# One ring of seven PSUM banks, a convolution folded into shifted projections, and a new order of steps

### Which function is being tuned?

```python
h = layernorm(x, ln1_w, ln1_b)                 # (8, 512, 128)
zxbcdt = h @ in_proj_w.T                       # z 256, xBC 384, dt 4 columns
xp = pad(xBC, 3 rows ahead)
conv = conv_b
for k in range(4):
    conv = conv + xp[:, k:k + L, :] * conv_w[:, k]
xBC = silu(conv)                               # xs 256, B 64, C 64 columns
...                                            # scan, gated norm, out_proj, MLP
q, k, v = x @ wq.T, x @ wk.T, x @ wv.T         # 16 heads of 8
probs = softmax(q @ k.T / sqrt(8))
...                                            # wo, 8 experts (all computed, top 2 weighed), layer 1
```

### Which lines change?

The banks 0 to 3 and 5 to 7 become one ring of seven that every use before the experts' second half takes in the order of ORDER, each waiting for the signal that the bank's last use left. The projection to xBC becomes four accumulated matmuls on the layer-normed input shifted by 0 to 3 tokens, each with the weight scaled by its tap; GpSimd makes the twelve scaled weights from a new table of 128 x 1536 floats loaded between the tables a and b. The convolution's VectorE and ScalarE steps go, and SiLU reads PSUM. From the second pair of heads on, q is copied out by ScalarE. WEAVE is new.

```diff
+Q_EARLY = 1
-PACK_A = dict(le=P, gt=P, blk=P, iota=E, winT=DIP, cw=3 * TAPS, cb=3, ...
+PACK_A = dict(le=P, gt=P, blk=P, iota=E, winT=DIP, cb=4, ...
+PACK_W = dict(cw=3 * TAPS * P)
-WEAVE = """kkkkkakkkaassxsssskskskkkxmkmkssmmxkkkskmmsmmxmmkmxmmsmxmmsmxmmsmamamamsamaamamsamsmxmmamaammsmaamammmaamasmaa
...
+WEAVE = """kkkkkkkkakaskkkaskkkxkkmmxxmmsmmmmsmmmxxkmmxmmmmssmmxxksssmmmmssmamamaskmmamasmamamaaammsaamsaammasammasmamaam
...
-    s = [("s", "dt")] + [("in", c) for c in range(3)] + [("s", "softplus"), ("s", "z")]
-    s += [("conv", c) for c in range(3)] + [("s", "rates"), ("s", "decays")]
+    s = [("s", "taps"), ("s", "dt")] + [("in", c) for c in range(3)] + [("s", "softplus"), ("s", "z")]
+    s += [("s", "rates"), ("s", "decays")]
+RING, NARROW = (3, 5, 6, 7, 0, 1, 2), (5, 6, 7)
-        turn_bank = lambda step: PS[TURN[step] % 2]
-        SCORE, O_BANK = (2, 3), 4
-        bank = lambda use: PS[5 + USE[use] % 3]
+        O_BANK = 4
+        ring, held, BANK, FREED = list(RING), dict(LEFT_BY_STAGE_A), {}, {}
+        for step in ORDER:
+            if step == ("gate", E):
+                ring = [b for b in ring if b in NARROW]
+            for name, signal, count in uses_of(step):
+                b = ring.pop(0)
+                ring.append(b)
+                BANK[name] = b
+                if b in held:
+                    FREED[name] = held[b]
+                held[b] = (signal, count)
+        bank = lambda use: PS[BANK[use]]
             sp.dma_start(tabs["a"][:, :], pack_a).then_inc(loaded["a"], 16)
+            sp.dma_start(tabs["w"][:, :], pack_w).then_inc(loaded["w"], 16)
             sp.dma_start(tabs["b"][:, :], pack_b).then_inc(loaded["b"], 16)
# TensorE
             def project(c):
-                mmul(bank_free(("in", c))[:, :], C["winT"][:, DI + c * P:DI + (c + 1) * P], hA[:, :], start=True,
-                     stop=True).then_inc(S["xbc_ps"], 1)
+                to = bank_free(("in", c))
+                if c == 0:
+                    pe.wait_ge(s_set["ones"], 4)
+                pe.wait_ge(S["tapped"], c + 1)
+                for k in range(TAPS):
+                    ins = mmul(to[:, :], taps[:, c, k, :], before[:, k:k + T], start=(k == 0), stop=(k == TAPS - 1))
+                ins.then_inc(S["xbc_ps"], 1)
# ScalarE
             def expand(g):
+                if g >= Q_EARLY:
+                    act.wait_ge(S["spread_ps"], 2 * g + 1)
+                    A(qx[:, g, :], bank(("expand q", g))[:, :], ACT.Copy).then_inc(S["qx"], 1)
             def project(c):
-                A(xbc[:, c, TAPS - 1:], bank(("in", c))[:, :], ACT.Copy).then_inc(S["xbc"], 1)
-                act.wait_ge(S["xbc"], 2 * c + 1)
-                A(xc[:, c, :], xbc[:, c, 0:T], ACT.Identity, scale=C["cw"][:, c * TAPS:c * TAPS + 1],
-                  bias=C["cb"][:, c:c + 1]).then_inc(S["xbc"], 1)
-            def conv(c):
-                act.wait_ge(S["conv"], c + 1)
...
-                    A(xc[:, c, :], xc[:, c, :], ACT.Silu).then_inc(S["xc"], 1)
+                    A(xc[:, c, :], got[:, :], ACT.Silu, bias=C["cb"][:, c:c + 1]).then_inc(S["xc"], 1)
# VectorE
-            def conv(c):
-                w = C["cw"][:, c * TAPS:(c + 1) * TAPS]
-                y = xc[:, c, :]
-                dve.wait_ge(S["xbc"], 2 * c + 2)
-                for k in range(1, TAPS - 1):
-                    link(V.scalar_tensor_tensor(y, xbc[:, c, k:k + T], w[:, k:k + 1], y, ALU.mult, ALU.add))
-                V.scalar_tensor_tensor(y, xbc[:, c, TAPS - 1:], w[:, TAPS - 1:TAPS], y, ALU.mult, ALU.add
-                                       ).then_inc(S["conv"], 1)
# GpSimd
+                if step == "taps":
+                    pool.wait_ge(loaded["a"], 16)
+                    pool.wait_ge(loaded["w"], 16)
+                    for c in range(3):
+                        own = C["winT"][:, DI + c * P:DI + (c + 1) * P].rearrange("p (k n) -> p k n", k=1)
+                        G.tensor_tensor(taps[:, c], taps[:, c], own.broadcast_to([P, TAPS, P]), ALU.mult
+                                        ).then_inc(S["tapped"], 1)
+                        pool.wait_ge(S["tapped"], c + 1)
```

More of the change, by code:

```diff
@@ L159, in uses_of @@
                 "norm 2": [("norm 2", "h2", 1)], "mlp down": [("mlp down", "s0", 1)]}.get(n, [])
+    if kind == "expand":
+        return [(("expand q", n), "qx", n + 1), (("expand k", n), "kx", n + 1)]
     if kind in ("gate", "up", "down") and n >= E:
         return []
-    signal = {"in": ("xbc", 2, 1), "seg": ("lex", 1, 1), "xtok": ("xtok", 1, 1), "grow": ("state", 1, 2),
+    signal = {"max": ("mx", 1, 1), "turn max": ("mr", 1, 1), "turn out": ("att", 1, 1), "score": ("ex", 1, 1), "in": ("xc", 1, 1), "seg": ("lex", 1, 1), "xtok": ("xtok", 1, 1), "grow": ("state", 1, 2),
               "y": ("yj", 1, 1), "mlp up": ("gel", 1, 1), "gate": ("sa", 1, 1), "up": ("hid", 1, 1),
@@ L165, in uses_of @@
               "norm 3": ("h3", 1, 1), "logits": ("lg", 1, 1)}.get(kind)
+    if step == ("in", 2):
+        return [(step, "xc", 4)]
     return [(step, signal[0], signal[1] * n + signal[2])] if signal else []
+RING, NARROW = (3, 5, 6, 7, 0, 1, 2), (5, 6, 7)
+LEFT_BY_STAGE_A = {0: ("vext", 1), 1: ("r1", 1), 2: ("r1", 2)}
 def order():
@@ L184, in build @@
         y_out = ctx.enter_context(nc.semaphore("y_out"))
-        loaded = {k: ctx.enter_context(nc.semaphore("loaded_" + k)) for k in "fsabc"}
+        loaded = {k: ctx.enter_context(nc.semaphore("loaded_" + k)) for k in "fsawbc"}
         s_set = {k: ctx.enter_context(nc.semaphore("setup_" + k)) for k in
@@ L190, in build @@
         tabs, C = {}, {}
-        for name, pack in (("f", PACK_F), ("s", PACK_S), ("a", PACK_A), ("b", PACK_B), ("c", PACK_C)):
+        for name, pack in (("f", PACK_F), ("s", PACK_S), ("a", PACK_A), ("w", PACK_W), ("b", PACK_B), ("c", PACK_C)):
             tabs[name] = sb("tab_" + name, [P, sum(pack.values())])
@@ L213, in build @@
         un = sb("un", [P, NT, D])
-        hA = sb("hA", [P, T])
+        before = sb("before", [P, TAPS - 1 + T])
+        hA = before[:, TAPS - 1:]
         hB = sb("hB", [P, T])
@@ L340, in build @@
         m_dram = nc.dram_tensor("m_scratch", [NH, 3, HA, TH], BF16, kind="Internal").ap()
-        TURNS = [step for step in ORDER if step[0] in ("max", "turn max", "turn out")]
-        TURN = {step: n for n, step in enumerate(TURNS)}
-        turn_bank = lambda step: PS[TURN[step] % 2]
-        SCORE, O_BANK = (2, 3), 4
[L347 to L354, removed]
-        bank = lambda use: PS[5 + USE[use] % 3]
+        O_BANK = 4
[11 more added lines that the diff above has]
+        bank = lambda use: PS[BANK[use]]
         gate_bank = lambda u: bank(("gate", u)) if u < E else PS[u % 2]
@@ L424, in bank_free, with ring_leaves @@
             def bank_free(use):
-                if USE[use] >= 3:
-                    _, signal, count = USES[USE[use] - 3]
+                if use in FREED:
+                    signal, count = FREED[use]
                     pe.wait_ge(S[signal], count)
                 return bank(use)
[L431 to L436, removed]
+            def ring_leaves(b):
+                signal, count = held[b]
+                pe.wait_ge(S[signal], count)
             def expand(g):
@@ L443, in expand @@
                     pe.wait_ge(S["q3"], 2)
-                else:
+                elif g == Q_EARLY:
                     pe.wait_ge(S["qx"], g)
-                    pe.wait_ge(S["kx"], g)
-                if prior(("expand", g), "score"):
-                    pe.wait_ge(S["ex"], prior(("expand", g), "score"))
+                to = [bank_free((use, g)) for use in ("expand q", "expand k")]
                 for a in range(3):
@@ L466, in max_score @@
                 own = slice(HROWS * h, HROWS * (h + 1))
-                mmul(turn_free(("max", n))[:, :], qx[own, g, j * P:(j + 1) * P], kx[own, g, :],
+                mmul(bank_free(("max", n))[:, :], qx[own, g, j * P:(j + 1) * P], kx[own, g, :],
                      start=True, stop=True).then_inc(S["mx_ps"], 1)
@@ L471, in turn_max @@
                 pe.wait_ge(S["mx"], MAXES * (g + 1))
-                nc.tensor.transpose(turn_free(("turn max", g))[0:MAXES, 0:P],
+                nc.tensor.transpose(bank_free(("turn max", g))[0:MAXES, 0:P],
                                     mx[:, g // NG, GH * (g % NG):GH * (g % NG + 1), :].rearrange("p h j -> p (h j)"),
@@ L483, in score @@
                     pe.wait_ge(S["m_load"], 32 * (g + 1))
[L484 to L488, removed]
+                to = bank_free(("score", n))
                 own = slice(HROWS * (h % 2), HROWS * (h % 2 + 1))
                 for k in range(2 * kp, 2 * kp + 2):
-                    ins = mmul(PS[SCORE[n % 2]][:, TH * (k % 2):TH * (k % 2 + 1)], kx[own, h // 2, k * P:(k + 1) * P],
+                    ins = mmul(to[:, TH * (k % 2):TH * (k % 2 + 1)], kx[own, h // 2, k * P:(k + 1) * P],
                                qx[own, h // 2, TH * half:TH * (half + 1)], start=True, stop=True)
```

(60 more changed lines are left out.)

33 lines of the change are left out of this document (15 added, 18 removed).

### What did one profiled run look like?

One profiled execution on the slowest core, in us unless ns is written; L12 is line 12 of the kernel. 1 busy time (PEld: TensorE's weight loads), 2 busy tenths in 40 slices (PEclk: granted clock), 3 DMA queues, 4 the chain that ended last, 5 costly groups with the idle time before them and its releaser, 6 DMA issues. The chain is left out here.

```text
span 212.0 us, 3849 instructions; the slowest of 8 cores (207.8 to 212.0 us)
## 1 busy us (share of the span) xinstructions
PE 193.2 (91%) x1361; PEld 126.2 (60%) x1361; DVE 142.9 (67%) x406; ACT 118.4 (56%) x233; POOL 53.3 (25%) x82
## 2 busy tenths in 40 slices
PE   6699799979899999999999999999998999799860
PEld 2255132242343455667668888699983579699860
DVE  3468979986788778877552665628757786637335
ACT  0379464583587766599889358662210137265421
POOL 0500062066587013661040010003003025400330
PEclk9999979985999999999999999999999999999998
DMA  6997000723312241120300000000000001401011
GB/s 118 294 339 271 0 3 1 206 58 113 118 19 102 62 128 51 18 105 0 118 3 0 0 5 0 0 5 0 0 0 0 3 0 50 127 14 37 25 40 49
DMA packets 6994, 13.16 MB, mean 62 GB/s; under 512 B 856, under 2 KB 5312, under 8 KB 6720
## 3 DMA queue, kind: packets, MB, share of 16 engines
q1 hardware_dynamic: 6720, 12.40, 19.5%
q0 software_dynamic: 256, 0.52, 0.7%
HBM read 11.10 MB, written 1.82 MB: 61 GB/s over the span
## 5 line engine op out<-in xcount | busy, mean ns | idle before, releaser
L1114 DVE TENSOR_REDUCE mx<-ps 128x1 f32<-128x512 f32 x64 | 41.1, 682 | 4.9 <-PE ps L467 4.7
L880 ACT ACTIVATE pr<-ps 128x512 f32<-128x512 f32 x64 | 35.2, 595 | 11.9 <-PE ps L491 11.5
L678 PE MATMUL ps<-h,tab_b 128*128 128x256 f32 x128 | 32.0, 384 | 0.0
L467 PE MATMUL ps<-keys,qx 64*128 64x512 bf16 x64 | 22.0, 396 | 3.4 <-DVE mx L1114 2.9
L678 PEld LDWEIGHTS ps<-h,tab_b 128*128 128x128 f32 x128 | 22.6, 190 | 3.8 <-issue 1.2
L565 PE MATMUL ps<-still 128*128 128x512 bf16 x68 | 19.7, 427 | 1.8 <-DVE still L1138 1.8
L1299 DVE TENSOR_TENSOR keys<-xbc,ps 128x512 f32<-128x512 f32 x16 | 11.0, 685 | 14.5 <-ACT xbc L989 13.9
L491 PE MATMUL ps<-qx,keys 64*128 64x256 bf16 x128 | 20.0, 275 | 0.4 <-ACT pr L880 0.2
L709 PEld LDWEIGHTS ps<-tab_b,keys 128*128 128x128 f32 x128 | 16.5, 191 | 1.7 <-issue 0.7
L505 PE MATMUL ps<-pr,vext 128*9 128x256 f32 x256 | 17.4, 394 | 0.0
L709 PE MATMUL ps<-tab_b,keys 128*128 128x128 f32 x128 | 17.0, 276 | 0.0
(11 more groups left out here) (277 smaller groups left out, 362.2 us busy)
## 6 DMA issues: line engine op xcount, KB each, us to landing
tab_c<-pack_c SPq DMA_DIRECT2D x7, 600.5 KB
tab_b<-pack_b SPq DMA_DIRECT2D x1, 3072.0 KB, 18.9
tab_a<-pack_a SPq DMA_DIRECT2D x1, 1308.0 KB, 10.0
xs_scratch<-zeros SPq DMA_DIRECT2D x1, 704.0 KB, 6.7
tab_c<-pack_c SPq DMA_DIRECT2D x1, 600.0 KB
ys_scratch<-pr SPq DMA_DIRECT2D x8, 64.0 KB, 1.5
tab_s<-pack_s SPq DMA_DIRECT2D x1, 384.5 KB, 6.5
tab_f<-pack_f SPq DMA_DIRECT2D x1, 259.5 KB, 4.3
```

The costliest lines, as they stand in the source:

```text
L467: mmul(turn_free(("max", n))[:, :], qx[own, g, j * P:(j + 1) * P], kx[own, g, :], start=True, stop=True).then_inc(S["mx_ps"], 1)
L678: ins = mmul(to[:, c * TH:(c + 1) * TH], chunk(w, 2 * e + c), h3[:, h * TH:(h + 1) * TH], start=True, stop=True)
L880: A(pr[:, GH * (u % 2) + i, :], PS[SCORE[n % 2]][:, :], ACT.Exp, scale=float(DH) ** -0.5).then_inc(S["ex"], 1)
L1114: V.tensor_reduce(mx[:, half, h, j:j + 1], turn_bank(("max", n))[:, :], AX.X, ALU.max).then_inc(S["mx"], 1)
```

### How fast was the old version?

| | before |
|---|---|
| time, median of 3 runs (all) | 218.91 us (214.83, 218.91, 235.99) |
| profiled execution, own time | 213.76 us |
| its span on the slowest core, 3 | 212.0 us |
| spans of the 8 cores | 207.8 to 212.0 us |
| PE busy | 193.2 us, 91% |
| DVE busy | 142.9 us, 67% |
| ACT busy | 118.4 us, 56% |
| POOL busy | 53.3 us, 25% |
| DMA | 13.16 MB |

### What did the forecast say?

The prediction took VectorE's max pass until about 42 us and TensorE from 60 us to bound the kernel; gains of 13 against 8.9 us of added matmuls took about 4 us off some 214: 210 us, range 203 to 218 us.

### What happened to the run time?

New time over old: 0.9379, so faster.

| | before | after |
|---|---|---|
| time, median | 216.99 us, 4 runs (214.83 to 235.99) | 201.56 us, 4 runs (201.05 to 202.17) |
| ratio after to before | | 0.9379, 95% interval 0.9328 to 0.943 |
| span of the slowest core | 212.0 us | 199.2 us |
| spans of the 8 cores | 207.8 to 212.0 us | 196.9 to 199.2 us |
| PE busy | 193.2 us | 185.8 us |

The ratio leaves out the executions in which some cores were granted a lower clock and took longer. By it, the changed kernel is 6.2% faster.

A forecast was written before the change was run, and what follows sets the result against it.

The forecast's parts named there:

- TensorE limits the kernel from 60 us on, and VectorE's reductions pace it before that: Whole kernel: VectorE's max pass paces until about 42 us; from 60 us TensorE has hardly a gap.
- nine more float32 matmuls cost 8.9 us: TensorE, folded projections: nine added float32 matmuls cost about 8.9 us, set against the gains.
- VectorE loses some 11 us of work: VectorE: nine multiply-adds (6.8 us) and seven q copies leave it, some 11 us in all.
- ScalarE, forecast about even: ScalarE: it takes seven copies and drops six, so its work stays about even.
- the first max matmul comes some 5 us sooner: Start of max pass: max matmul placed right behind its expand, so reductions start some 5 us sooner than at 21.90 us.
- the other four (4, 3, 1 and 5): Gains in us: constant matmuls replaced 4, idle ahead of max matmuls 3, clock 1, hidden two-bank waits 5.
- waits for two banks hide in TensorE's busy time, 5 us: TensorE's modelled busy time: hidden waits for two-bank turns give 5 us; called the weakest term.
- 3 us of idle time ahead of the max matmuls and 4 us of constant matmuls are given up: TensorE: 3 of 3.4 us idle ahead of max matmuls go; 4 of 7.2 us constant matmuls yield to real work.
- the clock returns 1 us: From 40 to 50 us: the 0.81 clock cost some 1.9 us, of which a denser phase may return 1.
- the phases after the max pass give nothing: From 60 us on: TensorE has hardly a gap, 19.67 of 20 us busy at 120 us.
- The strongest way to the other side: Whole kernel: TensorE limits throughout, hidden waits small, clock dips remain, only fillers saved: 219 us; slower had chance 0.20.

### Why the prediction had the side right and the size wrong

The prediction was 210 us, some 4 us gained on 214 us; the change gave a ratio of 0.9379 (0.9328 to 0.943), 201.56 us, below the range of 203 to 218 us.

The main cause of the outcome is the new order of steps and the ring of seven banks together, with the fold hidden in part in the gaps that the order leaves. Neither does it alone: the ring without the order, fold and moved copies gave a ratio of 0.987, the new order on the old pools of banks 1.174, and the changed kernel with the old pools took 254.33 us against 215.12 us for the kernel before. With the ring and the fold but the old order, core 7, at a clock of 0.997, spanned 209.9 us instead of 197.8 us. The reason is in TensorE's timeline: the new order issues up to four max matmuls or two expands in a row. Twelve expand matmuls in a row hold TensorE for 0.77 us until the next start, where six alone hold it for 0.76, and four max matmuls hold it for 0.53 us, where one alone holds it for 0.32. But they do so only when each use has a bank: with two banks shared TensorE stops for 0.8 to 1.4 us within the batch.

Point by point:

- **That TensorE limits the kernel from 60 us on, and VectorE's reductions pace it before that: right, with a reserve.** TensorE's busy time itself had room. Cut at the first score matmul and at the end of the max matmuls, the phase between shrank from 48.6 to 42.4 us although TensorE had idled only 2.4 us in it.
- **That nine more float32 matmuls cost 8.9 us: a step that failed.** Their busy time was sized well (11.1 against 3.1 us, 8.0 more), but it was entered in full against the gains. With the old order and the ring, core 7 spanned 4.8 us more with the fold (and the moved q copies) than without (209.9 against 205.1 us). Nine useless matmuls added to the kernel with the convolution on VectorE, 9.1 us busy, delayed the first score by some 2.6 us on cores 4 to 7. In the changed kernel the folded ones lie between batches of max matmuls that VectorE needs the time to reduce, and the kernel with them is faster than without.
- **That VectorE loses some 11 us of work: right**, 142.9 to 131.0 us. ScalarE, forecast about even, fell from 118.4 to 111.3 us; why was not followed.
- **That the first max matmul comes some 5 us sooner: right**, 17.16 instead of 21.90 us. Yet the first score came only 1.5 us sooner on the slowest cores (40.9 against 42.4 us), as the projections now stand between. The forecast names these 5 us among its gains, but its sum of 13 us is the other four (4, 3, 1 and 5); all five make 18 us, which against 8.9 us would have given some 205 us.
- **That waits for two banks hide in TensorE's busy time, 5 us: right in size, though it was a guess that no row measured.** The ring alone, with the old order, took the max matmuls from 21.9 to 19.3 us and the score matmuls from 19.8 to 17.1 us, 5.3 us together. It also took 2.9 us of idle time from ahead of the max matmuls; yet the span of a core near full clock fell only from 207.9 to 204.3 us, so what a group of matmuls gives up is in part lost again elsewhere.
- **What the new order does to TensorE's own time was not in the sum at all: the second step that failed.** With ring and fold in both, the new order took another 2.5 us from the max matmuls (19.3 to 16.8), 1.9 us from the score matmuls (17.5 to 15.6) and 2.0 us from the expands (6.6 to 4.6), 6.4 us together. The forecast let the order act only on when things start, on idle time and on the constant matmuls.
- **That 3 us of idle time ahead of the max matmuls and 4 us of constant matmuls are given up: right.** 3.4 us went to zero, and from 18 to 60 us the constant matmuls fell from 7.2 to 1.8 us. They were not dropped: they run ahead of 18 us now.
- **That the clock returns 1 us: too small for the slowest core.** From 20 to 60 us the eight cores had 0.83 to 0.98 before and 1.00 after. The slowest core stood 4.1 us above core 0 before and 1.7 us after, so evening out the cores alone is worth 2.4 of the 12.8 us of span.
- **That the phases after the max pass give nothing: nearly so.** The stretch from the last max matmul to layer 1's experts shrank from 77.5 to 74.2 us and the last stretch grew by 1.1 us, but 2.4 us of the first are score and values matmuls that now run earlier, and 0.7 us are bias matmuls that now run in the last stretch.
- **The strongest way to the other side, 219 us with the nine matmuls paid in full, was met in part by another kernel.** Ring and fold with the old order took 220.52 us against 219.24 us for the kernel before in the same comparison, a loss of 0.6% where the rival had 2.5%. There the folded matmuls stand ahead of the first max matmul (26.6 us, against 17.5 us in the changed kernel, core 7).

With the convolution back on VectorE and ScalarE, ring and order kept, the ratio was 0.978 instead of 0.938. The difference lies ahead of the first score (45.9 us on core 2, instead of 40.4 us), where TensorE then waited 6.4 us (core 7) for ScalarE's copies and VectorE. Useless matmuls in the fold's place did not bring it back, so filling TensorE is not what the fold is worth. How much of this is the multiply-adds, how much the places that the convolution's steps were given in that order, and how much the clock (0.90 instead of 1.00 there) was not taken apart. The q copies by ScalarE were not tried by themselves, so their share in the gain stays open.

The Trainium skill's page "Perfetto Trace Analysis", section "Matmuls", says that independent matmul groups should rotate through different PSUM banks so that one group's evacuation overlaps the next group's matmuls. The traces agree, and put a size to it that depends on the order: 1.3% with the old one, and over 50 us (254.33 against 201.56 us, in two comparisons) with the new one, part of it clock: on core 6, at 0.962 and 0.995, it is 41.9 us.

### What carries over to other kernels?

Banks and order are one choice. A pool of two banks allows batches of two, so a schedule with longer batches must come with more banks (17% were lost without them), and more banks bring little until the schedule has the batches (1.3%).

Work added to the limiting engine is not paid by its duration but by whether the engine waits at that point anyway. Here nine useless matmuls, 9.1 us long, delayed the next phase by some 2.6 us, and the fold, 8.0 us long, cost 4.8 us of span in the old order. Look for such a cost at an event close behind the change: the whole span hid the 2.6 us behind a difference of the clock after it.

A high busy share of pipelined matmuls still holds waits. Compare a group's busy time with that of the same instructions where nothing holds them, before calling it full: with the ring alone the max matmuls took 19.3 us instead of 21.9.

When phases are cut at events, count the instructions in each before a shorter phase is called faster: here some 3.1 of 3.3 us were matmuls that had moved across the cuts.

### What did the runs show of the hardware?

- Matmuls on different rows of TensorE that stand next to each other took hardly more time than one alone: from start to next start, six expand matmuls of 32 rows took 0.76 us and twelve 0.77 us; one max matmul of 64 rows 0.32 us, two 0.32 us and four 0.53 us.
- A low granted clock can stand beside a high busy share. In the kernel with added useless matmuls TensorE was busy 9.86 of 10 us from 30 to 40 us, and the clock there was 0.66; in the ten before it had idled 1.0 us, with one wait of 1.02 us that ended at 28.7 us. Not every such wait was followed by a dip: in the same kernel one of 1.86 us ended at 44.3 us, and the clock from 45 to 60 us was 1.00. In the changed kernel, which was busy 39.95 of 40 us from 20 to 60 us on core 2, it was 1.00 throughout. The levels are 1.2 and 2.4 GHz, so 0.66 is a stretch spent mostly at the lower. The Trainium skill's page "TensorE: Matmul & The Clock Gate", section "A second HAM failure mode: psum-queue depth-cycling", tells of short idle times between groups of matmuls that make the clock swing; the changed kernel on the old pools agrees in part, on core 6: it has waits of 0.8 to 1.4 us from 18 us on and 0.52 and 0.80 in the stretches of 35 to 40 and 40 to 45 us, though the clock was still 1.00 up to 35 us.
- The cores of one execution differed more before than after: 207.8 to 212.0 us with clocks of 0.961 to 0.992, then 196.9 to 199.2 us with 0.992 to 0.999. The spread between the cores narrowed together with the gaps in the schedule; that the gaps caused it was not tested.
